# Three attention tails of a one-core, multi-layer kernel: last group's denominators on TensorE, stages joined, two weight loads moved up, a copy moved ahead of the exponentials

## The edit

- The last of the eight groups has no gather, write and spread any more. Once its sums are copied out, TensorE multiplies each block of it by a constant 128x128 matrix (`denrow`, a new constant), which spreads the row of denominators over its band of 32 partitions in PSUM; ScalarE takes logarithm and exponential of minus that, and VectorE multiplies (in a3 it also subtracts the second softmax and squares). The blocks and halves are listed in `a.ends` (two for a0 and a1, four for a3).
- The barriers between `tiled` and `post` are gone. Blocks 0 and 1 wait for four groups, blocks 2 and 3 for seven and for the products of the last.
- The weights of f00 (with its tables) and of f3 are fetched once the attention's last copy is done. They lie behind the weights of a0 and of a3 now, and so do the buffers that are carved after them.
- In `windowed` ScalarE copies the turned probabilities of unit u-2 before the exponentials of unit u instead of behind them.

The diff; the other hunks only take the line `barrier(engine, "a0")`, `"a1"` or `"a3"` out on each engine:

```diff
@@ -81,6 +81,7 @@
         self.invert_at = {(i + 1, at): k for k, i in enumerate(last) if i + 1 < len(self.items)}
         self.even_at = {(i + 2, 14): k for k, i in enumerate(last) if i + 2 < len(self.items)} if sieve else {}
         self.per_even = 4 if halves == 2 else 1
+        self.ends = [(h, qb) for qb in range(2) for h in range(halves)]
         lead = 14 if halves == 2 else 6 if window else 12
         self.uses = [(0, k) for k in range(self.ring)]
         for i in range(1, len(self.items)):
...
@@ -165,13 +166,13 @@
 
 
 UNITS = 2 * QT
-STAGES = ["load", "ln0", "a0_prep", "a0", "a0_post"]
+STAGES = ["load", "ln0", "a0_prep", "a0_post"]
 for _l in range(DEPTH):
     for _b in range(BATCH):
         STAGES += [f"f0_prep{_l}{_b}", f"f0_att{_l}{_b}", f"f0_out{_l}{_b}"]
     STAGES += [f"f0_mlp{_l}"]
-STAGES += ["gate0", "ln1", "a1_prep", "a1", "a1_post", "f1", "gate1", "ln2", "f2", "gate2",
-           "ln3", "a3_prep", "a3", "a3_post", "f3", "gate3", "store"]
+STAGES += ["gate0", "ln1", "a1_prep", "a1_post", "f1", "gate1", "ln2", "f2", "gate2",
+           "ln3", "a3_prep", "a3_post", "f3", "gate3", "store"]
 COMPUTE = 3
 
 
...
@@ -289,6 +290,7 @@
 
         c = Carver()
         c.weights("a0", "a0_qk", "a0_wv", "a0_wo", "a0_cos", "a0_sin")
+        a0_weights = c.at
         B0 = tiled_buffers(c, A0)
         c.at -= B0.o.shape[1] * B0.o.shape[2] * B0.o.shape[3] + 8 * BL
         prep_at = c.at
...
@@ -300,9 +302,8 @@
                     c.bf16(3 * 2 * TOK).rearrange("p (x r t) -> p x r t", x=2, r=3))
         PB0 = prep_buffers(prep_at)
 
-        FW = []
         for l in range(DEPTH):
-            c = Carver()
+            c = Carver(a0_weights)
             c.weights(f"f0{l}", *(f"f0_{n}{l}" for n in ("qk", "wv", "wo", "w1", "w2", "vec", "b1")))
             if l == 0:
                 c.weights("f0_tables", "f0_tab")
...
@@ -321,6 +322,7 @@
 
         c = Carver()
         c.weights("a3", "a3_qk", "a3_wv", "a3_wo", "a3_vec", "a3_lam")
+        a3_weights = c.at
         B3 = tiled_buffers(c, A3)
         PB3 = prep_buffers(c.at - 4 * TOK * 2 - 8 * BL)
 
...
@@ -365,7 +367,7 @@
         c = Carver()
         c.weights("f2", "f2_w")
         signs = c.f32(P)
-        c = Carver()
+        c = Carver(a3_weights)
         c.weights("f3", "f3_wr", "f3_w1", "f3_b1", "f3_w2", "f3_b2")
         g3 = c.f32(8 * BL).rearrange("p (s t) -> p s t", s=8)
         mix3 = c.f32(TOK).rearrange("p (t d) -> p t d", t=TILES)
...
@@ -418,8 +420,8 @@
 
         def post_events(a):
             m = 16 * (a.halves == 2)
-            d = 16 * a.halves * a.steps
-            return Events("post_", den=d, out_den=d, back=d, inv=a.halves * a.steps, norm=a.per_even * a.steps, ms=m, log=m, rstd=m, on=m,
+            d = 16 * a.halves * (a.steps - 1)
+            return Events("post_", tail=len(a.ends), tail_log=len(a.ends), tail_inv=len(a.ends), last=2 * a.per_even, den=d, out_den=d, back=d, inv=a.halves * (a.steps - 1), norm=a.per_even * (a.steps - 1), ms=m, log=m, rstd=m, on=m,
                           out=BLOCKS, s=BLOCKS)
 
         PREP, ATT, POST = {}, {}, {}
...
@@ -566,6 +568,8 @@
                     if done is not None:
                         spread_out(done)
                 for i, s in a.after_rows.items():
+                    if s == a.steps - 1:
+                        continue
                     if i >= len(a.items):
                         gather(s)
                     if i + 1 >= len(a.items):
...
@@ -577,9 +581,10 @@
             after(sp, before(LOADS["a0"]))
             fetch("a0")
             attention(A0, ATT["a0"], B0)
-            after(sp, before(LOADS["f00"]))
+            sp.wait_ge(*ATT["a0"]["taken"](A0.fills * len(A0.items)))
+            fetch("f00")
             fetch("f0_tables")
-            for g in ("f00", "f01", "a1"):
+            for g in ("f01", "a1"):
                 after(sp, before(LOADS[g]))
                 fetch(g)
             fetch("f1")
...
@@ -588,7 +593,7 @@
                 after(sp, before(LOADS[g]))
                 fetch(g)
             attention(A3, ATT["a3"], B3)
-            after(sp, before(LOADS["f3"]))
+            sp.wait_ge(*ATT["a3"]["taken"](A3.fills * len(A3.items)))
             fetch("f3")
             res = out.rearrange("b (n p) d -> p (b n) d", p=P)
             for n in range(BLOCKS):
...
@@ -816,8 +821,16 @@
                         mm = pe.matmul(bank[2 + n % 2], wo[:, g, :], B.o[:, 0, g, blk(n)], start=(g == 0), stop=(g == 3))
                     mm.then_inc(e["out"].sem, 1)
 
+                for k, (h, qb) in enumerate(a.ends):
+                    pe.wait_ge(*ATT[a.name]["taken"](a.fills * len(a.items)))
+                    if k >= 2:
+                        pe.wait_ge(*e["tail_log"](k - 1))
+                    pe.matmul(bank[k % 2], R["denrow"][:, :], B.o[:, h, 3, SEQ + qb * BL:SEQ + (qb + 1) * BL], start=True, stop=True) \
+                      .then_inc(e["tail"].sem, 1)
                 for n in range(BLOCKS):
-                    pe.wait_ge(*e["norm"](a.per_even * 4 * (n // SB + 1)))
+                    pe.wait_ge(*e["norm"](a.per_even * (4 if n < SB else a.steps - 1)))
+                    if n >= SB:
+                        pe.wait_ge(*e["last"](a.per_even * (n - SB + 1)))
                     if a.halves == 2:
                         for g in range(4):
                             k = 4 * n + g
...
@@ -858,7 +871,6 @@
             projections(PREP["a0"], R["a0_qk"], 4)
             barrier(pe, "a0_prep")
             tiled(A0, ATT["a0"], B0, xnT, P, R["a0_wv"])
-            barrier(pe, "a0")
             post(A0, POST["a0"], B0, R["a0_wo"])
             barrier(pe, "a0_post")
 
...
@@ -1177,6 +1187,8 @@
                     act.wait_ge(*e["vmm"](t + 1))
                     act.activation(BF.V[:, t, :], bank[4 + t % 4], ACT.Copy).then_inc(e["vset"].sem, 1)
                 for u in range(UNITS):
+                    if u >= 2:
+                        moved(u - 2)
                     n = P + REACH if u >= 2 else P
                     x = P - REACH if u >= 2 else 0
                     act.wait_ge(*e["low"](u + 1))
...
@@ -1186,8 +1198,6 @@
                         for c in range(2):
                             act.activation(BF.P[:, u % 4, r, c * 256 + x:c * 256 + x + n], score_ring[u % 2][:, r * BL + c * 256:r * BL + c * 256 + n], ACT.Exp,
                                            bias=BF.low[:, u, r, c:c + 1], scale=8.0, accum_out=BF.sum[:, u, r, c:c + 1]).then_inc(e["probs"].sem, 1)
-                    if u >= 2:
-                        moved(u - 2)
                     if u % 2 == 0 and u >= 4:
                         take(u // 2 - 2)
                 moved(UNITS - 2)
...
@@ -1251,10 +1261,17 @@
                     else:
                         act.activation(sT[:, blk(n)], bank[2 + n % 2], ACT.Identity, bias=bias).then_inc(e["s"].sem, 1)
 
+                for k in range(len(a.ends)):
+                    act.wait_ge(*e["tail"](k + 1))
+                    act.activation(B.PT[:, k, :], bank[k % 2], ACT.Ln).then_inc(e["tail_log"].sem, 1)
+                    act.wait_ge(*e["tail_log"](k + 1))
+                    act.activation(B.PT[:, k, :], B.PT[:, k, :], ACT.Exp, scale=-1.0).then_inc(e["tail_inv"].sem, 1)
                 for n in range(BLOCKS):
                     if a.halves == 2:
                         for g in range(4):
                             k = 4 * n + g
+                            if k == 0:
+                                act.wait_ge(*e["last"](2 * a.per_even))
                             act.wait_ge(*e["ms"](k + 1))
                             if k >= 8:
                                 act.wait_ge(*e["on"](k - 7))
...
@@ -1579,11 +1593,23 @@
                         invert(a.invert_at[i, k])
                     if (i, k) in a.even_at:
                         even(dve, a, B, a.even_at[i, k])
-                for s in range(a.steps):
+                for s in range(a.steps - 1):
                     if s >= len(a.invert_at):
                         invert(s)
-                    if s >= len(a.even_at) if a.sieve else s == a.steps - 1:
+                    if a.sieve and s >= len(a.even_at):
                         even(dve, a, B, s)
+                for k, (h, qb) in enumerate(a.ends):
+                    t = slice(SEQ + qb * BL, SEQ + (qb + 1) * BL)
+                    dve.wait_ge(*po["tail_inv"](k + 1))
+                    if h == 0:
+                        dve.tensor_tensor(B.o[:, 0, 3, t], B.o[:, 0, 3, t], B.PT[:, k, :], ALU.mult).then_inc(po["last"].sem, 1)
+                    else:
+                        dve.scalar_tensor_tensor(out=B.o[:, 1, 3, t], in0=B.o[:, 1, 3, t], scalar=small[:, 7:8], in1=B.PT[:, k, :],
+                                                 op0=ALU.mult, op1=ALU.mult).then_inc(po["last"].sem, 1)
+                        dve.wait_ge(*po["last"](4 * qb + 2))
```

(16 more changed lines are left out.)

## The computation

```python
s = L0_attn(xn); g = silu(L0_ffn(xn))   # causal, window of 64, 16 heads of 8
x = x + s * g                           # L0_ffn: two small transformer layers, 8 heads of 64, windowed
s = L1_attn(xn); g = silu(L1_ffn(xn))   # causal, 16 heads of 8; product-key expert lookup
x = x + s * g
s = L2_attn(xn); g = silu(L2_ffn(xn))   # only x @ sign(w) matters here
x = x + s * g
s = L3_attn(xn); g = silu(L3_ffn(xn))   # below; 8 experts, two chosen
x = x + s * g

# L3_attn: two softmaxes over all keys, subtracted, root-mean-square norm per head
a1 = sdpa(q[..., 0, :], k[..., 0, :]); a2 = sdpa(q[..., 1, :], k[..., 1, :])
o = a1 - lam * a2
o = o * rsqrt(mean(o * o) + eps) * w * (1 - LAMBDA_INIT)
out = o.reshape(B, N, C) @ w_proj.T + b_proj
```

## The kernel as it stood

| | us |
|---|---|
| median of 3 runs | 2866.27 (2861.91 to 2867.52) |
| profiled execution | 2866.72 |
| its span in the trace | 2864.8 |
| TensorE busy | 2236.1 (78%) |
| VectorE busy | 1711.2 (60%) |
| ScalarE busy | 1381.5 (48%) |
| GpSimd busy | 309.2 (11%) |

### Its profile

The page is one execution under the profiler, slowest core; times in us unless marked ns, Lnnn a source line. Parts: engine busy times, 40 slices in busy tenths (PEclk is TensorE's granted clock), DMA queues, the critical chain, the costliest instruction groups (busy, mean ns, idle before and its releaser), DMA issues. The chain is left out here.

```text
span 2864.8 us, 48046 instructions
## 1 busy us (share of the span) xinstructions
PE 2236.1 (78%) x18931; PEld 993.3 (35%) x19034; DVE 1711.2 (60%) x3243; ACT 1381.5 (48%) x2896; POOL 309.2 (11%) x371
## 2 busy tenths in 40 slices
PE   5784898879886599868343454999999999958998
PEld 2551454435352232233222321222222222215775
DVE  4431766465763777614999427888888888522111
ACT  3351655445553366633000031677777777753333
POOL 2011321030302022310000001000011101100000
PEclk8896999989998699988555576999999999988999
DMA  3332000000001411110000003000001000001000
GB/s 103 92 74 79 1 1 1 1 30 1 1 1 63 122 24 39 35 54 1 3 3 3 3 8 111 1 13 27 4 26 28 27 18 12 32 16 60 1 1 15
DMA packets 42540, 81.25 MB, mean 28 GB/s; under 512 B 13011, under 2 KB 16380, under 8 KB 41164
## 3 DMA queue, kind: packets, MB, share of 16 engines
q1 hardware_dynamic: 42316, 78.18, 9.3%
HBM read 56.66 MB, written 20.45 MB: 27 GB/s over the span
## 5 line engine op out<-in xcount | busy, mean ns | idle before, releaser
L1238 ACT ACTIVATE arena<-psum 128x512 f32<-128x512 f32 (+2 forms) x1472 | 759.5, 584 | 299.7 <-PE psum L756 203.2
L1542 DVE TENSOR_REDUCE m_part<-psum 128x2 f32<-128x1024 f32 (+1 forms) x640 | 743.7, 1204 | 123.4 <-PE psum L723 107.1
L756 PE MATMUL psum<-arena 128*128 128x512 bf16 (+5 forms) x1593 | 447.0, 348 | 31.7 <-DMA arena<-arena 11.8
L785 PE MATMUL psum<-arena 128*32 128x512 f32 (+5 forms) x3392 | 378.7, 530 | 20.3 <-ACT arena L1238 8.4
L723 PE MATMUL psum<-arena 24*128 24x512 bf16 (+5 forms) x1664 | 292.5, 367 | 72.3 <-DVE m_part L1542 33.3
L756 PEld LDWEIGHTS psum<-arena 128*128 128x128 bf16 x1696 | 131.0, 97 | 438.7 <-ACT arena L1238 297.5
L1003 PE MATMUL psum<-arena 64*32 64x32 bf16 x6144 | 63.1, 190 | 177.1 <-issue 102.9
L723 PEld LDWEIGHTS psum<-arena 24*128 24x128 bf16 (+1 forms) x1664 | 72.4, 93 | 290.9 <-issue 150.2
L1984 POOL TENSOR_TENSOR arena<-arena 128x512 f32<-128x512 f32 x64 | 112.9, 1764 | 419.6 <-DVE arena L1659 419.6
L1083 PEld LDWEIGHTS psum<-arena 128*128 128x128 f32 x1024 | 134.7, 192 | 60.8 <-issue 60.3
L1441 ACT ACTIVATE arena<-psum,arena 128x512 f32<-128x512 f32 x128 | 87.9, 687 | 139.1 <-PE psum L1074 139.0
(11 more groups left out here) (252 smaller groups left out, 3110.8 us busy)
## 6 DMA issues: line engine op xcount, KB each, us to landing
parts<-arena SPq DMA_DIRECT2D x72, 256.0 KB, 3.5
arena<-dens SPq DMA_DIRECT2D x32, 512.0 KB
arena<-parts SPq DMA_DIRECT2D x64, 192.0 KB, 5.9
arena<-parts SPq DMA_DIRECT2D x64, 96.0 KB
arena<-in_f_w SPq DMA_DIRECT2D x2, 2048.0 KB
arena<-arena SPq DMA_DIRECT2D x128, 4.0 KB
arena<-in_f_tab SPq DMA_DIRECT2D x1, 2048.0 KB
arena<-in_f_qk SPq DMA_DIRECT2D x2, 1024.0 KB
```

What stands on the lines that cost most here:

```text
L756: mm = pe.matmul(dst[:, at:at + q1 - q0], keys_of(r, True, slot, c, slice(kt * P, (kt + 1) * P)), B.Q[a.key_rows(r, True), slot, c, base + ...
L785: mm = pe.matmul(dst[r, q0:q1], B.V[:, b, g, kt, r], p, start=first and k == 0, stop=last and k == len(segs) - 1, skip_group_check=True)
L1238: act.activation(B.PT[:, n % 8, 0:cols], bank[a.logit_banks[n % len(a.logit_banks)]][:, 0:cols], ACT.Exp, scale=a.scale) \
L1542: dve.tensor_reduce(row[:, h0:h1 + 1:h1 - h0], score_ring[r % 2].rearrange("p (r x) -> p r x", r=2)[:, :, 0:x1 - x0], AX_X, ALU.max).then_ ...
```

## Measured

New time over old: 0.9713, so faster.

| | before | changed |
|---|---|---|
| median, us | 2864.28 (2861.91 to 2867.52, 4 runs) | 2780.06 (2776.39 to 2786.78, 4 runs) |
| profiled execution, us | 2866.72 | 2776.39 |
| its span, us | 2864.8 | 2774.4 |

The ratio is 0.9713 (95% interval 0.9693 to 0.9734): 84 us less, where 75 were forecast. The measured time lies within the forecast range of 2780 to 2804 us, but only just: 0.06 us above its lower bound.

A forecast was written before the change was run, and what follows sets the result against it. The prediction took the program as a serial string of stages, with TensorE idle at the joints after three attentions for denominators and weights. Savings of 27 + 15 + 31 + 2 = 75 us from 2866 gave 2791 us, within 2780 to 2804.

The forecast's parts named there:

- First attention, forecast 27 us: First attention's end: blocks 0 and 1 run in idle time, next projection starts near 245 instead of 271.8 us; 27 us.
- what the forecast had set aside as a risk: First attention's end: the gain could be less if the early 4 MB fetch delays the seventh group's denominators; no size given.
- Second attention, forecast 15 us: Second attention's end: about 1.5 us of denominator products replace TensorE's 14.9 us idle, projections keep a warm clock; 15 us.
- Third attention, forecast 31 us: Third attention's end: first logarithm near 2540 instead of 2557.2, 17 us; TensorE's 14.2 us weight wait goes; together 31 us.
- ScalarE's copy ahead of the exponentials, forecast 2 us: Four windowed stages: TensorE waited only 3.5 us and was nine tenths busy, so reordering gives at most a few; 2 us.
- The forecast's way to end slower: Windowed stages: each exponential waits behind an earlier turn and copy, 1.3 us in 64 units, 83 us, 2874 us; slower 0.02.
- The four terms: Whole kernel: first attention 27, second attention 15, third attention 31, ScalarE's move 2 us; sum 75 us.

## Afterwards

### Why the prediction was right, and where its sizes were off

The kernel went from 2864.3 to 2780.1 us, 84 us less, where 75 were forecast; the forecast of 2791 us within 2780 to 2804 held by 0.06 us at its lower end. It counted from 2866 us, the median of three runs; from the 2864.3 of four its 75 us would have given 2789. The main cause is what the forecast named: at the ends of three attentions TensorE no longer stands idle while the last group's denominators go to memory and back, nor, at two of them, while weights load. With only the denominators moved to TensorE and the barriers gone the kernel took 2815.6 us against 2861.4 before, 46 us less; with everything but the early weights it took 2803.8 against 2780, so those are worth 23 us; with ScalarE's copy alone put back behind the exponentials it took 2794.4, so the copy's new place is worth 14.

- *First attention, forecast 27 us; 23.8 in the traces.* The forecast let two of the four projection blocks run in idle time and only the other two wait for the seventh group; they did so. It let the projections end at 242 us, and the next stage's projection start at 245, by times of the trace before; both came near that (242.9 and 245.6), but in the changed trace everything before ran 2.4 us earlier (the last logits at 205.9 instead of 208.3 us), so that the times agree in part by luck. What was lost is what the forecast had set aside as a risk: the 4 MB of weights, issued 0.6 us behind the read of the seventh group's denominators, stretched that read from 7.5 to 12.9 us. With the fetch held until the read had landed, it took 8.1 us, the next stage came 4.3 us sooner, and the kernel took 2774.4 us. The Trainium skill, page "DMA: Bandwidth & Descriptors", section "Queues, rings and completion order", says that on each DMA engine descriptors are taken up in ring order but may finish out of it, and that completion is not first in, first out per issuing engine. No run here shows in which order descriptors finished; what they show beside it is that being issued first did not shield the read (12.9 us with the weights behind it, 7.5 without).
- *Second attention, forecast 15 us; 12.9 in the first trace, 14.6 in the second trace of the same kernel.* The term is right. The forecast let the projections keep the higher clock; that held in the second trace (two products with the constant matrix in 1.99 us, granted clock 1.00), while in the first they took 3.66 us at 0.55.
- *Third attention, forecast 31 us; 33.0 in the trace.* Both halves, 17 us for the denominators and 14 for the weights, are right: the first logarithm of the norm comes 9.2 us after the last copy of the attention's sums (2483.6 against 2474.4 us, of which 0.6 us is the copy) instead of 26.8, and the 14.2 us of waiting for weights are gone. TensorE also starts the experts faster, with its first 32 small products in 4.5 us instead of 7.0 (the row printed for the kernel before shows 19 of them, 4.19 us); they took 5.2 to 5.7 us in three other traces with the early fetch, and 7.0 in the two with the late one.
- *ScalarE's copy ahead of the exponentials, forecast 2 us; 10 in the traces, 14 in the times.* This is the term that was mis-sized. The forecast read from the waits of one windowed stage that TensorE waited 3.5 us for ScalarE's copy, and since TensorE was nine tenths busy it valued the reordering at 2 us for all four stages. But the 3.5 us belong to each stage, and they are real stalls in filling and draining the pipeline: with the copy in front they are gone, save for 1.4 us of waiting for VectorE's half, and each stage takes 58.2 us instead of 60.5 to 61.4. That row, times four, allowed up to 14 us; 3.5 - 1.4 = 2.1 us per stage came of it. With the copy back behind the exponentials the wait is 3.5 us again and the four stages are 10 us longer. The remaining 4 us lie outside them and are not explained.
- *The missing barriers* were not given a term of their own. Put back alone they cost 8 us by the times (2788.1 against 2780.4 us): nothing at the first attention, where two of the four blocks wait for the seventh group anyway, 4.3 us at the second and 1.8 at the third. So of the 46 us the larger part is the denominators' trip; taking out the barriers alone, from the kernel before, was not tried.
- *The forecast's way to end slower*, exponentials held up by the copy in front of them, did not happen: ScalarE does wait for the turn (15.8 us in a windowed stage), but with the copy behind it waits as long for VectorE ahead of the exponentials (16.4 us), and that wait is down to 0.4 us with the copy in front.

The surplus of 9 us over the forecast is thus for the most part the copy (8 to 12 us more than forecast), with the slowed read at the first attention against it. The four terms come to 80 us in the traces; the 4 us that the times show beyond that are not placed.

### What to carry to other kernels

In a chain of stages, price each joint by what the next stage's first instruction waits for last, in order: here denominators, then a barrier, then weights, and taking one away pays only up to the next. A wait that is read from one stage's row is to be multiplied by the number of such stages before it is called small, even where the engine is nine tenths busy. When a large load is moved up beside a small transfer that something waits for, let the load wait until the small one has landed, if it still comes in time: here that gave 4.3 us in the trace of the stage, and 6 us between medians whose intervals overlap.

### What the runs showed of the hardware

- A read of 512 KB of denominators, spread over 32 partitions each, took 7.5 to 8.1 us from issue to consumer with nothing behind it (three traces: 7.53, 7.60, 8.14), and 11.9 to 13.6 us (four traces) when 4 MB of weights were issued 0.6 us later from the same engine.
- The granted clock scatters between executions of the same code. The feed-forward layer behind the second windowed stage took 49.8 us at a mean granted clock of 0.90 in one trace of the changed kernel and 45.1 us at 1.00 in the one with the held fetch, with the same instructions:

```profile
496.80:546.60 49.80, 43.11 (x89) 17.64 (x88) 22.73 (x32) 18.14 (x26) 0.00 (x0) 0.90 0.00 0
```

```profile
494.90:540.00 45.10, 38.33 (x89) 15.95 (x88) 22.70 (x33) 18.04 (x26) 0.00 (x0) 1.00 0.00 0
```

A difference of a few microseconds between two single traces of such a kernel is therefore placed in a stage only if the stage's instructions or waits differ too.
